# Deformable convolution after a residual network: offsets stored by channel then part, and one transfer for both images' shortcut and result rows

### What is the reference?

```python
x = x + L0(gn(x))     # small residual U-net: 3x3 convs at full, half and quarter resolution, two deconvs
x = x + L1(gn(x))     # deformable 3x3 convolution

# L1, with xn = gn(x)
off = conv3x3(xn, w_off) + b_off            # 18 channels: dy and dx of 9 taps
for tap k: val[k] = bilinear(xn, row + ky - 1 + dy[k], col + kx - 1 + dx[k])
out = sum_k w_def[:, :, k] @ val[k]
```

### What was edited?

- `offd` is laid out [image, 32, part, strip, 512]: by channel, then part. Storing a tile takes three transfers (one a part, runs of 1 KB) instead of one (runs of 3 KB). Channel and part then have one pitch, so that an image's half of the offsets of four strips is one load with 54 rows instead of three with 18: 4 loads instead of 12 for each group of strips. The rows of the selection matrix are put in the same order.
- The shortcut rows and the result rows of both images go in one transfer: 2 and 2 for each strip instead of 4 and 4.
- The shortcut rows of the first two strips are loaded in `first_strips`, behind the second load of offsets, and no longer after all stores.
- Counts of the semaphores follow. The general path (a loop that runs only where an offset is larger than the windows' reach) follows too.

```diff
-OFF_LOADS = 16 * 2 * PARTS * IMAGES
+OFF_LOADS = 16 * 2 * IMAGES
...
-        offd = nc.dram_tensor("offd", [IMAGES, ODD_AT, STRIPS + 2, PARTS * 2 * PS * HALF_W], BF16, kind="Internal").ap()
+        offd = nc.dram_tensor("offd", [IMAGES, ODD_AT, PARTS, STRIPS + 2, BANK], BF16, kind="Internal").ap()
...
-                    eng.dma_start(offd[b, 0:OFFC, strip, :], zeros_b[0:OFFC]).then_inc(pads_in, 16)
+                    eng.dma_start(offd[b, 0:OFFC, :, strip, :], zeros_b[0:OFFC].rearrange("c (p n) -> c p n", n=BANK)
+                                  ).then_inc(pads_in, 16)
...
                 first = 1 + 8 * (2 * (batch // 2) + loc) + 4 * (batch % 2)
-                dst = offd[bass.ds(b, 1), :, first:first + 4, :].rearrange("b c s n -> (b s) c n")
-                sp.dma_start(dst, offp[:, n % SLOTS].rearrange("c p n -> c (p n)")).then_inc(parts_out[n % SLOTS], 16)
+                for part in range(PARTS):
+                    dst = offd[bass.ds(b, 1), :, part, first:first + 4, :].rearrange("b c s n -> (b s) c n")
+                    sp.dma_start(dst, offp[:, n % SLOTS, part]).then_inc(parts_out[n % SLOTS], 16)
...
                 for b in range(IMAGES):
                     for h in range(2):
-                        for part in range(PARTS):
-                            lo = (2 * part + h) * PS * HALF_W
-                            src = offd[b, 0:OFFC, bass.ds(QUAD * q, QUAD + 2), lo:lo + PS * HALF_W]
-                            at = CH * h + OFFC * part
-                            dst = offs[at:at + OFFC, slot, b].rearrange("c (s n) -> c s n", s=QUAD + 2)
-                            sp.dma_start(dst, src).then_inc(offs_in[slot], 16)
+                        src = offd[b, 0:OFFC, :, bass.ds(QUAD * q, QUAD + 2), PS * HALF_W * h:PS * HALF_W * (h + 1)]
+                        dst = offs[CH * h:CH * h + HALF_K, slot, b].rearrange("c (s n) -> c s n", s=QUAD + 2)
+                        sp.dma_start(dst, src.rearrange("c p s n -> (c p) s n")).then_inc(offs_in[slot], 16)
...
             def strip_rows(d, t, j, two):
 
-                return d[:, :, bass.ds(2 * PS * t + (PS * j + 2 * two - 1), 2), :].rearrange("b c i w -> b c (i w)")
+                return d[:, :, bass.ds(2 * PS * t + (PS * j + 2 * two - 1), 2), :].rearrange("b c i w -> c b (i w)")
 
             def load_x1(t, j):
 
                 for two in range(2):
-                    for b in range(IMAGES):
-                        dst = x1t[CH * two:CH * two + CH, j, b]
-                        if isinstance(t, int) and t == 0 and j == 0 and two == 0:
-                            first = x1d[b, :, 0, :]
-                            src = bass.AP(first.tensor, first.offset, [[H0 * W0, CH], [0, 2], [1, W0]])
-                            sp.dma_start(dst.rearrange("c (i w) -> c i w", w=W0), src).then_inc(x1_in[j], 16)
-                        else:
-                            sp.dma_start(dst, strip_rows(x1d, t, j, two)[b]).then_inc(x1_in[j], 16)
+                    dst = x1t[CH * two:CH * two + CH, j]
+                    if isinstance(t, int) and t == 0 and j == 0 and two == 0:
+                        for i in range(2):
+                            first = x1d[:, :, 0, :].rearrange("b c w -> c b w")
+                            sp.dma_start(dst[:, :, W0 * i:W0 * (i + 1)], first).then_inc(x1_in[j], 16)
+                    else:
+                        sp.dma_start(dst, strip_rows(x1d, t, j, two)).then_inc(x1_in[j], 16)
 
             def store_strip(t, j):
                 sp.wait_ge(strip_sum, 2 * t + (j + 1))
                 for two in range(2):
-                    for b in range(IMAGES):
-                        src = outt[CH * two:CH * two + CH, j, b]
-                        if isinstance(t, int) and t == 0 and j == 0 and two == 0:
-                            sp.dma_start(out[b, :, 0, :], src[:, W0:2 * W0]).then_inc(out_done[j], 16)
-                        else:
-                            sp.dma_start(strip_rows(out, t, j, two)[b], src).then_inc(out_done[j], 16)
+                    src = outt[CH * two:CH * two + CH, j]
+                    if isinstance(t, int) and t == 0 and j == 0 and two == 0:
+                        first = out[:, :, 0, :].rearrange("b c w -> c b w")
+                        sp.dma_start(first, src[:, :, W0:2 * W0]).then_inc(out_done[j], 16)
+                    else:
+                        sp.dma_start(strip_rows(out, t, j, two), src).then_inc(out_done[j], 16)
...
                 for i in range(SLOTS):
-                    sp.wait_ge(parts_out[i], MARGIN + (b * 32 + 16))
+                    sp.wait_ge(parts_out[i], MARGIN + (b * 96 + 48))
                 sp.wait_ge(pads_in, IMAGES * 32)
                 load_offs(0, 0)
...
                     load_windows(0, j)
                 load_offs(1, 1)
+                for j in range(2):
+                    load_x1(0, j)
...
             sp.wait_ge(off_split, IMAGES * 8 + SLOTS)
-
-            for j in range(2):
-                load_x1(0, j)
...
             with sp.Fori(0, STRIPS // 8 - 1) as h:
-                load_offs(2 * h + 2, 0)
-                strip_pair(4 * h + 2)
-                strip_pair(4 * h + 3)
-                load_offs(2 * h + 3, 1)
-                strip_pair(4 * h + 4)
-                strip_pair(4 * h + 5)
+                for slot in range(2):
+                    load_offs(2 * h + (2 + slot), slot)
+                    strip_pair(4 * h + (2 + 2 * slot))
+                    strip_pair(4 * h + (3 + 2 * slot))
...
                 dve.wait_ge(strip_conv, 4 * (s + 1))
-                dve.wait_ge(x1_in[j], uses * 64)
-                dve.wait_ge(out_done[j], MARGIN + ((uses - 1) * 64))
+                dve.wait_ge(x1_in[j], uses * 32 + 16 * (1 - j))
+                dve.wait_ge(out_done[j], MARGIN + ((uses - 1) * 32))
                 dve.tensor_tensor(outt[:, j], psum[:, SUM_BANKS[0]:SUM_BANKS[1] + 1, 0:HALF_STRIP], x1t[:, j],
                                   ALU.add).then_inc(strip_sum, 1)
...
         for part in range(PARTS):
-            s[:, OFFC * part + 2 * k + 1, k, 0] = 1.0
-            s[:, OFFC * part + 2 * k, k, 1] = 1.0
+            s[:, PARTS * (2 * k + 1) + part, k, 0] = 1.0
+            s[:, PARTS * 2 * k + part, k, 1] = 1.0
```

More of the change, by code:

```diff
@@ L717, in _ @@
                 sp.wait_ge(pm_out[i], MARGIN + (IMAGES * 2 * 64))
-                sp.wait_ge(parts_out[i], MARGIN + (IMAGES * 2 * 16))
+                sp.wait_ge(parts_out[i], MARGIN + (IMAGES * 2 * 48))
             for margin in MARGIN_SEMS[3:]:
@@ L760, in _ @@
             for j in range(2):
-                sp.wait_ge(out_done[j], MARGIN + (64 * (STRIPS // 2) + 32 * (1 - j)))
+                sp.wait_ge(out_done[j], MARGIN + (32 * (STRIPS // 2) + 32 * (1 - j)))
             def g_unit(b, t, opar, u):
@@ L767, in g_unit @@
                     for h in range(2):
-                        lo = (2 * part + h) * PS * HALF_W
-                        src = offd[bass.ds(b, 1), 0:OFFC, bass.ds(2 * t + (opar + 1), 1), lo:lo + PS * HALF_W]
+                        src = offd[bass.ds(b, 1), 0:OFFC, part, bass.ds(2 * t + (opar + 1), 1), PS * HALF_W * h:PS * HALF_W * (h + 1)]
                         dst = g_offs[OFFC * part:OFFC * part + OFFC].rearrange("c (r h x) -> c r h x", h=2, x=HALF_W)[:, :, h, :]
@@ L1302, in take_offsets @@
                 act.wait_ge(off_split, b * 8 + (n + 1))
-                act.wait_ge(parts_out[slot], MARGIN + (b * 32 + 16 * (n // SLOTS)))
+                act.wait_ge(parts_out[slot], MARGIN + (b * 96 + 48 * (n // SLOTS)))
                 by_half = src.rearrange("p (r h x) -> p r h x", h=2, x=HALF_W)
@@ L1640, in inner_terms @@
                         for s in range(SLOTS):
-                            dve.wait_ge(parts_out[s], MARGIN + (b * 32))
+                            dve.wait_ge(parts_out[s], MARGIN + (b * 96))
                             dve.wait_ge(pm_out[s], MARGIN + (b * 128))
@@ L1924, in _ @@
             dve.wait_ge(strip_conv, 4 * STRIPS + 2)
-            dve.wait_ge(x1_in[0], 64 * (STRIPS // 2) + 32)
-            dve.wait_ge(out_done[0], MARGIN + 64 * (STRIPS // 2))
+            dve.wait_ge(x1_in[0], 32 * (STRIPS // 2) + (16 + 32))
+            dve.wait_ge(out_done[0], MARGIN + 32 * (STRIPS // 2))
             dve.tensor_tensor(outt[0:CH, 0, :, 0:W0], psum[0:CH, LAST_BANKS[0]:LAST_BANKS[1] + 1, 0:W0],
```

### What did one profiled run look like?

How to read it: one execution, slowest core, us unless ns; L and a number is a source line. 1 busy time by engine, 2 the same in 40 slices (tenths; PEclk the granted TensorE clock), 3 DMA queues, 4 the chain that set the end, 5 groups by cost and what they waited for, 6 DMA issues and landing times.

```text
span 1371.4 us, 42739 instructions
## 1 busy us (share of the span) xinstructions
PE 1072.0 (78%) x17334; PEld 675.1 (49%) x17334; DVE 886.0 (65%) x1379; ACT 668.6 (49%) x901; POOL 62.2 (5%) x87
## 2 busy tenths in 40 slices
PE   0799999975836999999767675888786878687875
PEld 0243346752312333467533254677565666566664
DVE  4878751527938777624279475888676867686870
ACT  0533433003444324330033774887776867586871
POOL 0000000000240000000002600000000000000000
PEclk9999999998877999999998778999999999898998
DMA  9000022204570000222034453433333333333341
GB/s 187 1 1 2 2 89 64 64 2 115 122 204 24 1 1 1 89 63 64 2 83 102 127 136 105 118 109 108 112 106 101 107 108 109 92 111 106 110 117 41
DMA packets 94709, 109.87 MB, mean 80 GB/s; under 512 B 12607, under 2 KB 81855, under 8 KB 92856
## 3 DMA queue, kind: packets, MB, share of 16 engines
q1 hardware_dynamic: 86056, 101.74, 27.6%
q10 hardware_dynamic: 8464, 5.37, 1.7%
HBM read 74.85 MB, written 32.22 MB: 78 GB/s over the span
## 4 chain that ended last, share of the span: by engine, by line
issue 47%; PE 38%; DVE 5%; ACT 3%; DMA 2%; POOL 2%; SPq 1%; ACTq 0%; POOLq 0%; DVEq 0%
PE psum L838 21%; PE psum L907 12%; DMA xm<-x 2%; PE psum L971 2%; DVE v L1632 1%; PE psum L948 1%; SPq L528 1%; POOL offr L2009 1%; POOL offp L2013 1%; ACT xm L1383 1%; PE psum L929 1%; DVE xm L1798 1%; PE psum L938 1%; DVE stats L1801 0%; PE psum L985 0%
## 5 line engine op out<-in xcount | busy, mean ns | idle before, releaser
L838 PE MATMUL psum<-v,u 64*64 64x512 f32 x3072 | 337.9, 597 | 17.9 <-DVE v L1632 12.7
L1455 ACT ACTIVATE dist<-psum 128x1024 f32<-128x1024 f32 x288 | 288.9, 1025 | 53.3 <-PE psum L1034 43.7
L1845 DVE TENSOR_SCALAR dist<-dist 128x1024 f32<-128x1024 f32 x288 | 198.2, 689 | 120.3 <-ACT dist L1455 119.7
L1081 PE MATMUL psum<-hat,win 64*64 64x144 f32 x4096 | 207.6, 332 | 86.7 <-DMA win<-pixd 45.5
L838 PEld LDWEIGHTS psum<-v,u 64*64 64x64 f32 x3072 | 133.3, 134 | 220.9 <-issue 220.5
L1081 PEld LDWEIGHTS psum<-hat,win 64*64 64x64 f32 x4096 | 160.3, 145 | 121.0 <-issue 119.0
L1855 DVE TENSOR_TENSOR hat<-dist 128x512 f32<-128x512 f32 x288 | 194.4, 684 | 0.3
L1458 ACT ACTIVATE val<-psum 128x864 f32<-128x864 f32 (+3 forms) x230 | 146.9, 676 | 94.8 <-PE psum L1081 87.1
L1154 PE MATMUL psum<-val,wdefs 64*64 64x256 f32 x1944 | 164.7, 394 | 32.5 <-ACT val L1458 24.2
L1034 PE MATMUL psum<-offs,sels 61*64 61x256 bf16 x2304 | 138.8, 287 | 19.7 <-issue 11.7
L1154 PEld LDWEIGHTS psum<-val,wdefs 64*64 64x64 f32 x1944 | 91.5, 137 | 46.3 <-issue 42.9
(11 more groups left out here) (144 smaller groups left out, 1094.8 us busy)
## 6 DMA issues: line engine op xcount, KB each, us to landing
win<-pixd SPq DMA_DIRECT2D x256, 68.0 KB
win<-pixd SPq DMA_DIRECT2D x128, 136.0 KB
raw<-x SPq DMA_DIRECT2D x16, 512.0 KB, 7.6
x1d<-xm SPq DMA_DIRECT2D x16, 512.0 KB, 6.0
pixd<-turned SPq DMA_DIRECT2D x64, 128.0 KB, 5.0
x1t<-x1d SPq DMA_DIRECT2D x128, 64.0 KB, 2.2
out<-outt SPq DMA_DIRECT2D x126, 64.0 KB, 2.1
offd<-offp SPq DMA_DIRECT2D x16, 384.0 KB
```

The costliest lines, as they stand in the source:

```text
L838: mm = pe.matmul(o, u4[half, i, v, ky, :], V[half, at:at + CHUNK, cg, v, :], start=start, stop=stop, skip_group_check=True)
L1081: mm = pe.matmul(dst[:, :, :, q:q + PS], win[half, j, b, block_ + h, :], rows, start=True, stop=True, skip_group_check=True)
L1455: act.activation(dist_at(j, n), psum[:, slot:slot + 2, :], ACT.Abs).then_inc(dist_abs, 1)
L1845: dve.tensor_scalar(d, d, 1.0, 1.0, ALU.min, ALU.subtract).then_inc(hats_made, 1)
```

### How long did it take before?

| | before |
|---|---|
| median of 3 runs | 1370.67 us (1370.42 to 1372.49) |
| profiled execution | 1373.18 us, span 1371.4 us |
| PE, DVE, ACT busy | 78%, 65%, 49% of the span |
| q1 (SP's transfers) | 86056 packets, 101.74 MB, 27.6% of 16 engines |
| first to last strip sum on DVE | 835.7 to 1353.5 us |

### Did it help?

The edit saved 5.2% of the run time.

| | before | after |
|---|---|---|
| median in one comparison | 1370.55 us (1369.78 to 1372.49, 4 runs) | 1300.45 us (1296.08 to 1303.17, 4 runs) |
| profiled execution | 1373.18 us, span 1371.4 us | 1300.54 us, span 1298.7 us |
| PE, DVE, ACT busy | 78%, 65%, 49% of the span | 82%, 68%, 52% of the span |
| first to last strip sum on DVE | 835.7 to 1353.5 us | 812.6 to 1281.3 us |

The ratio is 0.9484, 95% interval [0.9455, 0.9512]: 70.1 us faster, where 58.6 were forecast. The time lies in the forecast's range, near its lower end.

What follows compares the result with a forecast made beforehand. SP's issuing of transfers was taken to bound the strip loop, making windows late for PE. Terms -45.5 (loop), -6.1 (first strips) and -7 (second image's x) sum to -58.6: 1314.6 profiled, 1312 us median, range 1298 to 1340.

Steps and rivals of the forecast that it cites:

- The bound and its relief: Strip loop: SP's issuing makes windows late; with fewer issues PE's waits go, -45.5 us (-25 to -50).
- results and shortcuts (19.6 us a turn): Strip loop on SP: four issues a round instead of eight, 2.76 us for 5.21, saving 19.6 a turn.
- the offset loads' 8.3: Strip loop on SP: four offset loads instead of twelve save 8.3 us a turn.
- The rival that issuing is not the limit: Strip loop keeps its pace, only the two terms outside it come: 1358 us, chance 0.07.
- larger transfers take proportionally longer to issue: Strip loop: rival that SP stays the bound, merged issues costing twice (1.06 us); loop -25, total 1333, chance 0.12.
- Second image's x: Between the images: x shares engines with offset stores; smaller store packets let the root run at 411, -7 us.
- The step on x alone: Between the images: last quarter of x lands at 402.3 instead of 412.5; with this alone -10 us.
- the stores pay for it: Between the images: store packets wait for x packets, 7.0 us a store instead of 4.7; fourth store lands 9 later.
- First strips: Ahead of the loop: strip 2's first group starts at 843.5 instead of 849.60, -6.1 us (-10.5 to +4).
- the price of a store: Offset stores: 1 KB packets at 0.046 us make each store 0.55 us dearer, from 0 to +1.8.
- The slower rival: Offset stores: 1 KB packets cost as much as 3 KB ones, 0.121 us; +20, total 1391 us, chance 0.06.
- a sign of being wrong: Signs against the forecast included store packets of 1 KB above 0.06 us and a start of the strips after 790.

Runs made afterwards that it cites:

- the merge alone: Kernel before with only results and shortcuts merged over both images, 2 + 2 transfers a round for 4 + 4; old offsets and shortcut place: 1327.07 us, ratio 0.9643.
- sixteen issues: Changed kernel with results and shortcuts each in eight issues a round, sixteen in place of four, same bytes: 1413.17 us, ratio 1.0295.
- the cut stores alone: Kernel before with each offset store cut into three of 1 KB a row; old layout, four engines and twelve loads kept: 1356.58 us, ratio 0.9845.
- the eight a round: Changed kernel with shortcuts in eight issues a round in place of two, same bytes: 1345.94 us, ratio 0.9794.

### Why was the prediction right, and where it was off?

- **The bound and its relief: right.** Forecast -45.5 (-25 to -50), measured -49.1 behind strip 2's first group. A round's four issues take 1.46 + 1.65 = 3.11 us in the round shown (forecast 2.76: the price of 0.69 was that of the instruction alone, without what stands between two of them), windows are never late, SP waits for PE. The 2.45 us from the last issue of a late window to its use are 2.34 to 2.45 in four late rounds of the kernel before, but 4.20 in one (1078.30 to 1082.50). Of the two savings of the loop, results and shortcuts (19.6 us a turn) carry it; the offset loads' 8.3 fall into slack. Both halves were nearly right as issue times, but the sum did not need the second. The rival that issuing is not the limit is out: issues were added and taken away, and the strips followed. It was the one that the rule of the Trainium skill in "DMA: Bandwidth & Descriptors", section "Issuing engines are not separate DMA queues", would have favoured; in this loop starting the transfers does set the pace. That larger transfers take proportionally longer to issue is out too: single issues with two runs have a median of 0.657 us (last section), not 1.06.
- **What the loop's sum left out: the granted clock.** That -45.5 and -49.1 are so near is in part luck, for two terms are missing and nearly cancel. From first to last sum PE is busy 401.1 us before and 389.6 after, for the same products: the granted clock of that stretch is 0.93 before and 0.98 after, 0.97 in the merge alone and 0.91 with sixteen issues, where waits are longest. In the late round of the earlier trace rows the clock is 1.00 (2.4 GHz, the upper of its two levels) before PE's 8.02 us of idling and 0.50 (1.2 GHz, the lower) at its end, and the 24 products behind it take 1.72 us; at 1032.03, after a wait of 0.39 at 1.00, 24 such products take 1.14. So a late window costs more than its wait. Against these 11.5 us, PE's other idle time in the strips grew from 71.2 to 79.1: 45.5 + 11.5 - 7.9 = 49.1.
- **Second image's x: right in size.** Forecast -7, measured -10.5 in the profiles (root at 407.6 and 412.2 with the change, 406.5 to 408.8 in four more kernels with its stores; 417.9 to 420.8 in three with the old store). The step on x alone, 402.3, met the 402.02 of the trace, but in part by luck: the quarter was issued by 390.61, not 392.94, and took 11.4 us, not 9.4. The two queues take turns as assumed, 65 and 64 packets in the microsecond from 399 to 400 (rows below); there a pair took 4 / 64 = 0.063 us, not 0.073. What failed is "the stores pay for it": the fourth store was forecast to land 9 us later, and ACT's row stands at 400.25, 1.3 later; nor did the second store hold up the last quarter.
- **First strips: the mechanism failed.** Forecast -6.1 (-10.5 to +4), measured -13.1, outside its ends. The step that was wrong is "the price of a store", +0.55 each. Its numbers hold for a store alone; the mix that I took them from was x or nothing, but the stores run beside pixel stores, and there the mix with stores of 3 KB took 73 us of engines per MB and that with cut ones 56 to 61. Counted from the root, the first load of offsets stands at 352.7 against 355.4, 2.7 us earlier, where 2.2 later was forecast; the last landing, 405.9 behind the root, 9.2 earlier than forecast (833.2 - 418.1 = 415.1). From the fifth store to the last landing it was 23.8 us (789.68 to 813.49), where 25.5 + 2.2 was forecast: in place of +0.55 a store some -0.4 here, and -0.7 in the first half. So strip 2's windows came before they were wanted, and the 8 us of waiting for them never arose. Of the 13.1 us, 3.5 are sampling's earlier start (358.8 from the root against 362.3) and 9.6 came in the strips: the wait of 16.21 fell by 15.7, but PE's other waits up to strip 2's first group grew by about 5 and its busy time by 1. The other half of this step, that the move takes 5.4 us out of SP's way, is worth nothing: the landing moves back by as much.
- **The slower rival** (stores at 0.121 for 1 KB) is out by the same rows: 0.045 alone, at most 0.863 x 16 x 3 / 628 = 0.066 in the mix of pixel and offset stores (678 packets less 50 small ones). This upper bound passes the 0.06 that was named as a sign of being wrong; the strips start at 766.41, far from the other sign, 790.
- **By parts.** The merge alone gives 0.9643 and the cut stores alone 0.9845. Their product is 0.9494; the whole change has 0.9484 and 0.9456. The move and the fewer loads add nothing that shows.

The two queues from 399 to 400 us in the changed kernel, SP's (q1) and that of the x loads (q10):

```profile
q1 hardware_dynamic: 65, 0.06, 17.1%
q10 hardware_dynamic: 64, 0.03, 10.8%
```

### What carries over to other kernels?

Where a queue's issuing engine is full, count its issues before its bytes: merging transfers pays until the pace of the next limit is reached, and nothing after, so find that pace first (here 15.1 us a strip) and don't add up savings beyond it. Price a transfer from a stretch where it runs beside the same neighbours as in the stretch that matters (alone, or beside another queue, two thirds of the true cost came out here), and over the whole of that stretch, not its dearest part. A wait on PE costs more than its length if the granted clock falls with it. Moving a transfer to an earlier place in a queue gains only if what it is put ahead of isn't waited for next.

### What did the runs show of the hardware that was not expected?

Stores of 3 KB packets on four engines cost little alone (0.249 x 16 x 5 / 169 = 0.118 us each), but beside 1 KB pixel stores the mix takes half as much engine time again as its parts, 73 us per MB over the stretch and 97 in its dearest five microseconds; with cut stores the same mix takes 56 to 61. In those five microseconds it moved only 98 GB/s, the others 161 to 233 in the stretches shown beside it, so it is not a total rate that was reached. Spreading the stores over all engines brings the landing forward most, though the engines spend as much time as before. What in the memory or the engines makes this pair dear stays open, and so does whether the size of the packet or the length of the transfer counts; the addresses alone are excluded.

The time of an issue grows more slowly than the rows or runs that it names. Single issues of shortcuts with 32 channels (the eight a round), and with 64 channels and two runs (the changed kernel), in ns min/median/max:

```profile
L606 SPq DMA_DIRECT2D x1t<-x1d x252: 315/316/1778, 780.1 to 1308.3; - x126
```
```profile
L603 SPq DMA_DIRECT2D x1t<-x1d x63: 607/657/1480, 781.4 to 1253.4; - x63
```

With 64 channels and one run the median is 532. In a group each costs more, since other instructions stand between the issues and single ones take much longer: eight of 32 channels take 4.0 to 4.9 us, 0.5 to 0.6 each, four of 64 take 2.56, 0.64 each. A sum is best made from whole groups.
